# Norming and turning the early tiles ahead of the projections in an attention and FFN kernel

### What is the reference?

```python
# attention with 16 heads of 64, query i sees keys j with |i - j| <= 256
a = layernorm(x)
q = (a @ Wq.T + bq) / 8;  k = a @ Wk.T + bk;  v = a @ Wv.T + bv
x = x + layernorm(softmax(q k^T in the band) @ v)
# feed-forward, 1024 -> 4096 -> 1024
h = relu(layernorm(x) @ W1 + b1)
x = x + layernorm(h @ W2 + b2)
```

### Which lines change?

The order of the prelude puts statistics, norm and turning of tiles 2 to 7 ahead of every projection except chunk 0 of group 0 (which stands between the norm of tiles 4, 5 and the rest) and chunk 0 of group 1 (which ends the prelude). Chunks 1 of both groups and chunk 2 of group 0 move into the first slots. Tiles 8 to 11 were loaded as soon as their buffers were free; now they are loaded once V's first weights have landed, and their statistics, norm and transposition stand 8 slots later. The masks and the bias b1 get a semaphore of their own and are loaded behind tiles 4 to 7, so TensorE starts on three constants instead of five; bv is requested right behind them.

```diff
-    return (stats(2) + stats(3) + apply(0) + stats(4) + turned(0) + kq(0, 0) +
-            stats(5) + apply(1) + stats(6) + kq(0, 1) + turned(1) +
-            stats(7) + apply(2) + kq(0, 2) + turned(2) + kq(1, 0) + kq(1, 1))
+    return (stats(2) + stats(3) + apply(0) + turned(0) + stats(4) + stats(5) + apply(1) + kq(0, 0) +
+            stats(6) + stats(7) + turned(1) + apply(2) + turned(2) + kq(1, 0))
...
-    spread(kq(1, 2) + vee(0, 0) + kq(0, 3) + kq(1, 3) + vee(1, 0), -7, 6)
+    ahead = kq(0, 1) + kq(1, 1) + kq(0, 2) + kq(1, 2)
+    spread(ahead, -7, -3)
+    spread(vee(0, 0) + kq(0, 3) + kq(1, 3) + vee(1, 0), -3, 6)
...
-        extra[-6 + i] += [("l0", 8 + i), ("l1", 8 + i)]
-        extra[2 * i].append(("ap", 8 + i))
-        extra[3 + 2 * i].append(("tr", 8 + i))
-    extra[-2] += [("rs", BATCH_OF[8]), ("nm", BATCH_OF[8])]
+        extra[2 + i] += [("l0", 8 + i), ("l1", 8 + i)]
+        extra[8 + 2 * i].append(("ap", 8 + i))
+        extra[11 + 2 * i].append(("tr", 8 + i))
+    extra[6] += [("rs", BATCH_OF[8]), ("nm", BATCH_OF[8])]
...
     def tensor_program(pe):
-        pe.wait_ge(s_const, 16 * 5)
+        pe.wait_ge(s_const, 16 * 3)
...
     def sync_program(sp):
-        for dst, src in ((bk, bk_d), (bq, bq_d), (ident, ident_d), (masks, masks_d), (b1, b1_d)):
+        for dst, src in ((ident, ident_d), (bk, bk_d), (bq, bq_d)):
             sp.dma_start(dst[:], src[:, :]).then_inc(s_const, 16)
         for t in range(4, 8):
             load_x(t)
+        for dst, src in ((masks, masks_d), (b1, b1_d)):
+            sp.dma_start(dst[:], src[:, :]).then_inc(s_late, 16)
+        sp.dma_start(bv[:], bv_d[:, :]).then_inc(s_bv, 16)
...
-                if t < 4:
-                    sp.wait_ge(s_ap, t - 1)
-                    load_x(t + 6)
-                    load_x(t + 8)
-                elif t == 7:
-                    sp.dma_start(bv[:], bv_d[:, :]).then_inc(s_bv, 16)
+                if t == 7:
+                    sp.wait_ge(s_ap, 2)
+                    sp.wait_ge(s_wv[0], 16)
+                    for later in range(8, 12):
+                        load_x(later)
```

More of the change, by code:

```diff
@@ L317, in build_program @@
     s_const = sem("const_loaded")
+    s_late = sem("masks_and_b1_loaded")
     s_wk = [sem(f"wk_loaded{c}") for c in range(8)]
@@ L710, in vector_program @@
         v.wait_ge(s_b2, 16)
+        v.wait_ge(s_late, 16 * 2)
         for it in forder:
@@ L794, in scalar_program @@
                 if name == ("k", 0, 0):
-                    a.activation(bqs[:], bq[:], ACT.Copy, scale=0.125)._wait_ge(s_const, 16 * 5).then_inc(s_set, 1)
+                    a.activation(bqs[:], bq[:], ACT.Copy, scale=0.125)._wait_ge(s_const, 16 * 3).then_inc(s_set, 1)
                 if name == ("q", 0, 0):
@@ L813, in scalar_program @@
                 ci = name[2]
+                if ci == H_EARLY[0]:
+                    a.wait_ge(s_late, 16 * 2)
                 a.activation(h_of(ci), ps_J[use[name] % 3], ACT.Relu, bias=b1[:, ci:ci + 1])._wait_ge(
@@ L854, in pool_program @@
             load_kq(c)
-        g.wait_ge(s_const, 16 * 5)
+        g.wait_ge(s_late, 16 * 2)
         w1_free = [("k", 8, 3), ("k", 8, 7), ("q", 8, 3), ("q", 8, 7), ("v", NKT - 1, 0), ("v", NKT - 1, 1),
```

### Where does the old version spend its time?

The page is one execution under the profiler, slowest core; times in us unless marked ns, Lnnn a source line. Parts: engine busy times, 40 slices in busy tenths (PEclk is TensorE's granted clock), DMA queues, the critical chain, the costliest instruction groups (busy, mean ns, idle before and its releaser), DMA issues.

```text
span 1684.8 us, 29383 instructions; the slowest of 8 cores (1681.8 to 1684.8 us)
## 1 busy us (share of the span) xinstructions
PE 1624.2 (96%) x11460; PEld 740.9 (44%) x11460; DVE 929.9 (55%) x1529; ACT 713.6 (42%) x1005; POOL 370.1 (22%) x486
## 2 busy tenths in 40 slices
PE   3999999999999999989999999999999999999997
PEld 2354444444444444444444444444444444444443
DVE  3566777778787878885434435345254353343223
ACT  3465676767676666677322213113122131231111
POOL 2133445555555544455100000000000000000000
PEclk8899999999999999999999999999999999999999
DMA  9621484666658422455863523523434244342102
GB/s 214 117 68 33 89 136 72 109 103 88 126 82 126 71 60 67 138 170 170 249 144 95 138 75 101 124 82 115 104 109 117 76 125 101 101 106 70 50 12 75
DMA packets 140338, 177.20 MB, mean 105 GB/s; under 512 B 69680, under 2 KB 102576, under 8 KB 137904
## 3 DMA queue, kind: packets, MB, share of 16 engines
q1 hardware_dynamic: 126096, 135.48, 31.0%
q0 software_dynamic: 14112, 39.85, 13.8%
HBM read 132.31 MB, written 67.11 MB: 118 GB/s over the span
## 4 chain that ended last, share of the span: by engine, by line
PE 89%; DVE 4%; ACT 2%; DMA 2%; issue 2%; SPq 0%; DVEq 0%; POOL 0%; ACTq 0%; POOLq 0%
PE ps L600 26%; PE ps L581 24%; PE ps L562 12%; PE ps L553 7%; PE ps L518 5%; PE ps L456 5%; PE ps L490 4%; PE ps L501 4%; DVE neg_sb L673 1%; PE ps L533 1%; ACT pT_sb L788 1%; DMA xe_sb<-x 1%; PE ps L479 1%; DMA cl_sb<-ctx 1%; DMA wq_sb<-wq 1%
## 5 line engine op out<-in xcount | busy, mean ns | idle before, releaser
L581 PE MATMUL ps<-x2T_sb,w_sb 128*128 128x512 bf16 x1952 | 423.1, 379 | 3.8 <-ACT hb_sb L826 3.8
L788 ACT ACTIVATE pT_sb<-ps 128x1024 bf16<-128x1024 f32 x320 | 327.6, 1024 | 169.1 <-PE ps L501 123.9
L871 POOL TENSOR_TENSOR pT_sb<-pT_sb,masks_sb 128x512 bf16<-128x512 bf16 (+1 forms) x320 | 307.8, 962 | 264.4 <-ACT pT_sb L788 263.8
L673 DVE TENSOR_REDUCE neg_sb<-ps 128x2 f32<-128x1024 f32 (+2 forms) x256 | 305.3, 1192 | 106.5 <-PE ps L456 105.7
L581 PEld LDWEIGHTS ps<-x2T_sb,w_sb 128*128 128x128 bf16 x1952 | 190.6, 98 | 235.0 <-ACT hb_sb L826 4.8
L600 PE MATMUL ps<-w2a_sb,hb_sb 128*128 128x512 bf16 x1024 | 226.2, 379 | 0.0
L725 DVE TENSOR_TENSOR f_sb<-ps,b_sb 128x1024 f32<-128x1024 f32 x32 | 39.2, 1224 | 298.6 <-PE ps L600 298.6
L600 PEld LDWEIGHTS ps<-w2a_sb,hb_sb 128*128 128x128 bf16 x1024 | 100.2, 98 | 120.9
L562 PE MATMUL ps<-xnT_sb,wk_sb 128*128 128x512 bf16 (+1 forms) x576 | 143.2, 376 | 10.0 <-DMA wk_sb<-wk 7.0
L553 PE MATMUL ps<-wv_sb,xnT_sb 128*128 128x512 bf16 x544 | 138.3, 382 | 0.0
L456 PE MATMUL ps<-kT_sb,qT_sb 64*128 64x128 bf16 (+3 forms) x1216 | 124.9, 279 | 13.7 <-DVE neg_sb L673 11.6
(11 more groups left out here) (80 smaller groups left out, 1385.9 us busy)
## 6 DMA issues: line engine op xcount, KB each, us to landing
x_sb<-x SPq DMA_DIRECT2D x62, 512.0 KB, 5.0
ctx<-cx_sb SPq DMA_DIRECT2D x64, 256.0 KB, 3.0
cl_sb<-ctx SPq DMA_DIRECT2D x32, 512.0 KB, 4.8
x<-x_sb SPq DMA_DIRECT2D x32, 512.0 KB, 5.7
xo_sb<-x SPq DMA_DIRECT2D x32, 512.0 KB, 5.1
o<-f_sb SPq DMA_DIRECT2D x32, 512.0 KB, 3.6
w1b<-w POOLq DMA_DIRECT2D x32, 256.0 KB, 4.9
w2b<-w POOLq DMA_DIRECT2D x32, 256.0 KB, 5.2
```

The costliest lines, as they stand in the source:

```text
L581: mm = pe.matmul(ps_h[n % 4], w1[:, ci * 1024 + e8 * 128:ci * 1024 + e8 * 128 + 128], x2T[:, e8 * 512:e8 * 512 + 512], start=(e8 == 0), st ...
L673: v.reduce_max(nb[:, 2 * p:2 * p + 2], ps_S.rearrange("p (h k) -> p h k", h=2)[:, :, 0:n], axis=AX, negate=True)._wait_ge(s_S, pair_no(u, ...
L788: a.activation(pT[u % 2][:, 1024 * p:1024 * p + 1024], ps_T, ACT.Exp)._wait_ge(s_T, pair_no(u, p)).then_inc(s_ex, 1)
L871: g.tensor_tensor(part, part, mask, op=ALU.mult)._wait_ge(s_ex, pair_no(u, p)).then_inc(s_mk, 1)
```

### How fast was the old version?

| | us |
|---|---|
| median of 3 runs | 1687.55 |
| the three runs | 1686.58, 1687.55, 1929.81 |
| the profiled execution, own time | 1686.34 |
| its span on the slowest core | 1684.8 |
| TensorE busy (PE) | 1624.2, 96% |
| VectorE busy (DVE) | 929.9, 55% |
| ScalarE busy (ACT) | 713.6, 42% |
| chain that ended last: TensorE | 89% |

### What was expected?

TensorE was taken to bound the kernel almost everywhere, but starved in the first 60 us. Saving 13.75 us less 4.1 us for two chunks leaves 9.6 us, perhaps 1 us more: 1677 us, range 1670 to 1684.

### What happened to the run time?

Faster: a run takes 0.73% less time than it did.

The changed kernel takes 0.9927 of the time of before, 95% interval [0.9913, 0.9941]: 0.73% or some 12 us less. Its undisturbed runs took 1674.40, 1674.66 and 1675.84 us. (Three more fell with one die on a lower clock, so the plain median of the six, 1691.16 us against 1687.64 us for the kernel before, says nothing of the change.) The span of the slowest core fell from 1684.8 to 1673.0 us.

A forecast was written before the change was run, and what follows sets the result against it.

The forecast's parts named there:

- the first 512-wide projection at 28 us: Start of the kernel: batch 1 no longer waits behind the eviction at 22.12 us, so 28 replaces 41.75 us, saving 13.75 us.
- a norm of two tiles with statistics and turning: Before the first 512-wide projection: each norm of two tiles takes 2.4 us plus about 1.7 us of statistics and turning.
- two chunks that used to fill the gap: Early projections: two small chunks must still be done, four groups like the one of 1.04 us, costing 4.1 us.
- fewer waits on VectorE's maxima: First slots: taking four tiles' statistics out may return another 1 us of waits on the maxima.
- the idle stretch from 22 to 29 us: DMA engines saturated: 2 MB of tiles 8 to 11 stand ahead of the second chunk's weights; projections go on at 29.05 us.
- The way to the other side: Tiles 8 to 11 land after their statistics come up, holding up maxima and scores: 15 us back, 1692 us; slower chance 0.02.
- what is won ahead of a stage bound by TensorE reaches the end: Whole kernel: the savings come ahead of a TensorE-bound stage, so they should reach the end; 9.6 us after the chunks.

### Why was the prediction right, and where a term was off?

The main cause of the gain is the order of the work on the engines: the norms and turnings of tiles 4 to 7 no longer wait behind a projection chunk whose weights land late. In the median of the eight cores the first 512-wide projection starts at 28.09 us and not at 41.80 us. With the new order alone, the loads and statistics of tiles 8 to 11 put back, the kernel took 1672.53 us, 0.9912 [0.9885, 0.9939] of the time before; the whole change took 0.9927 [0.9913, 0.9941]; with one chunk put back ahead of the norms it took 1682.45 us, 0.9975 [0.9964, 0.9985].

- The prediction was 1677 us with a range of 1670 to 1684 us, a small gain. The measured time is 1674.4 to 1675.8 us.
- It put the first 512-wide projection at 28 us instead of 41.75 us, because one norm no longer waits behind an eviction and the other no longer behind a whole chunk. The median core shows 28.09 us, a saving of 13.7 us as predicted; between the slowest cores of the two kernels it is 41.75 to 29.15 us, or 12.6 us. The working was rougher than its result: it reckoned 4.1 us for a norm of two tiles with statistics and turning, and on the slowest core the step from one norm to the next took 4.8 us (19.45 to 24.26 us).
- It charged 4.1 us for two chunks that used to fill the gap. They now take four groups of 1.03 to 1.05 us at 36 to 44 us, 4.2 us: right.
- It allowed 1 us of fewer waits on VectorE's maxima, from moving four tiles' statistics out of the first slots. This term was too small, and its cause is not what the new order needed. Between the first 512-wide projection and the first product of probabilities with V, 2.8 us were recovered in the median of the cores. TensorE's idle time there did not shrink (on the slowest cores 2.91 us before, 3.42 us after). What went is the slow running behind two waits of 1.16 and 1.75 us: there the granted clock was 0.72 from 60 to 72 us, and eight 256-wide matmuls took 1.89 us instead of 1.04 us. Moving the statistics is one way to lose it: in the old order, with the loads and statistics moved alone, the clock reads 1.00 in these 12 us and this part lasts 42.90 us instead of 44.53 us (medians). In the new order the statistics had no such effect: with them back in the first slots this part lasts 43.96 us, with them late 45.92 us. There the K and Q chunks moved into the first slots are what is left to explain it, being TensorE work that ScalarE evicts, while VectorE is free for maxima and statistics. This is read from the traces; no run had the early norms without these chunks in the slots.
- It read the idle stretch from 22 to 29 us as tiles 8 to 11 standing ahead of the weights. That is half of the story. With the loads and statistics moved alone, in the old order, the weights took 5.4 us instead of 8.6 us to land, the first 512-wide projection came at 37.68 us (median), and the kernel took 1683.74 us, 0.997 [0.9951, 0.9989] of the time before. Once the order is new, nothing waits for these weights, and the time of the loads makes no difference to the start: with early loads and late statistics the projection starts at 28.15 us and the first product with V comes at 74.12 us, with late loads at 28.09 and 74.17 us (medians).
- The way to the other side, tiles 8 to 11 landing after their statistics come up and costing 15 us, did not happen as told: they are requested at 38.07 us, their statistics start at 63.41 us, and VectorE does not wait for them. A small part of it came by another way: the late statistics share slots with V's evictions on VectorE, 3.12 us for one slot's work, and cost 1.9 us in the median.
- That what is won ahead of a stage bound by TensorE reaches the end held: 11.63 us at the first product with V, 11.8 us in the slowest core's span.

Left open: what the shorter list of constants that TensorE waits for, with the changed sequence of the first transfers, brings by itself; it was not run alone. It is small beside the order. TensorE begins at 12.55 us instead of 13.39 us in the median (13.23 instead of 14.63 us on the slowest cores). And the kernel with one chunk put back, which has the new constants and late loads, starts the 512-wide projection only 1.1 us ahead of the one with late loads alone, which has the old constants (36.56 and 37.68 us).

### What carries over to other kernels?

In a program of fixed order, look at what stands behind an instruction that waits for a transfer: work that is ready, on every engine that evicts for it, waits too. Put all preparation that needs only data already there ahead of the first work that needs a late transfer, and keep that work as filler for slots whose pace another engine sets. Choose the filler by who evicts it: here the statistics next to V's evictions, which VectorE does too, made the maxima late, and moving them from beside chunks evicted by ScalarE to there cost 1.9 us (median of the eight cores).

### What did the runs show of the hardware?

The profile's clock column did not show the slow start of the changed kernel. It reads 1.00 throughout the first 60 us, yet the seven recorded matmuls of the first 512-wide group took 3.19 us, while eight of them took 1.90 us at 38.60 us. The kernel before took 3.57 us for eight at its own restart, and there the column reads 0.50, the lower level, from 40 to 44 us (columns as in the stretches above):

```profile
40.00:44.00 4.00, 2.94 (x13) 1.30 (x12) 0.69 (x1) 1.23 (x3) 0.00 (x0) 0.50 1.01 159
```

The pace is nearly the same, 0.456 us for one matmul after the change and 0.446 us before. In these traces the duration of one shape, and not the column alone, tells which level a restart ran at. So the clock line's rise from 8 to 9 in the first slices does not show that the changed kernel starts at the higher level.
